# Gated cross-attention with routed experts on one core: queries, keys and values as three fp32r products of split operands, the row maxima transposed into the projections' banks, and the first expert tiles and late tile table in other places

## The chip, the core and the metric

The kernel runs on one core of a Trainium2 chip. The metric is the device time in microseconds (us) of one execution; lower is better. Engines are named as in the profile: PE is TensorE (PEld its weight loads), DVE is VectorE, ACT is ScalarE, POOL is GpSimd, SP is SyncE, which here only issues DMAs.

## What is computed

```python
# x: 64 x 128 x 256, ctx: 64 x 128 x 256, 16 heads of 16, E = 8 experts of 256 -> 512 -> 256, two per token
q = heads(layernorm(x) @ Wq + bq)
k, v = heads(ctx @ Wkv + bkv)
a = softmax(q @ k.T / 4 + mask) @ v
x = x + tanh(g_xattn) * (merge(a) @ Wp + bp)
n = layernorm(x)
p = softmax((n @ Wg + bg) / 5)
gates = top_2(p) / sum(top_2(p))
x = x + tanh(g_ffn) * sum_e gates[e] * (gelu(n @ W1[e] + b1[e]) @ W2[e] + b2[e])
```

All inputs and outputs are fp32.

## The kernel before

The work is written out by hand, one instruction stream for each engine, tied by semaphores. It has two phases that overlap by a little.

**Attention** goes over 16 groups of 4 batches (512 tokens). A turn `t` has 8 units `w`, two for each batch of group `t`, and each unit is half of the heads of a batch. In unit `w` PE computes `scores(u, s)`: for unit `u` the scores with queries on the rows (L1158, into `psS`), from which DVE takes the row maxima (`row_max`, L795), and for unit `s`, five units behind, the scores with keys on the rows and the maxima taken off (L1165, into `psT`), which ACT turns into exponentials `pT` (`exps`, L639). `scores` of one unit waits for the maxima (`nm_rdy`) and the exponentials (`p_rdy`) of the unit before. Around that, each turn has work for other groups: for the next group (`ahead`) keys, queries and values (L1238, L1245, L1254) and the transposes of the normalized x (L1224); for the group after it the transposes of the context (L1217); for the group two behind (`tail`) the transposes of the normalized sum (L1231), the router (L1263) and the ranks (L1271 to L1276). All these results go through two PSUM banks in turn, `psW`, in the order of the list `W_PLAN`: the job at place n may start once the job at place n-2 has been read out (`bank_free`). The maxima are transposed (`max_transposed`, L1194) into another bank, `psA`, which the output projection (`project`, L1202) and the residual (`residual`, L820) use too, so it also waits for `x1_rdy`, which `residual` gives. ACT copies the transposed maxima out (`max_out`, L644) and SP sends them into `q_a`. In odd units PE weights the values (`values_weighted`, L1181).

DVE does in a turn, in this order around its `row_max`: the sum of the layer (`residual`, L820, and its statistics, L826), the transposes of the attended values (`turned`, L801; `normalize`, L808 and L813), in unit 1 `normal_x1` (L849, the bias `nb` with which ACT then normalizes 4 batches in L669) and `destinations` (L902 to L906), the routing in units 3 to 7 (`gates`, L883 to L890, in unit 7). POOL normalizes x (L537), adds a bias (L546), scatters the routed rows (L553) and splits W2 (L558, `w_lo`, in eight turns).

**Experts** run over 71 tiles of 256 routed rows (`TILES`). For a tile PE transposes its rows into `psW` (`tile_transposed`, L1332), computes `hidden` (L1347: 24 products of 256 columns, as three fp32r products of split operands) and `expert_out` (L1361, 24 more). One loop body `tile(i, k)` on PE is `hidden` of tile j+1, the transposes of tile j+2, `expert_out` of tile j. DVE splits the transposed rows (`x_out`: `xe_hi` L1037, `xe_lo` L1039), the gelu's output (`h_out`, L1054) and W1 (`first_weights`, L1047) and writes `y` (`y_out`, L1064 and L1068). ACT does gelu (L744, L745) and the upper part of W1 (L731). POOL adds `y` to the output with indirect DMAs (L598), SP loads the tiles (L461). The last group's routing is done between the first twelve tiles (`last_group`), whose own table (`early_table`) leaves that group out; the other tiles follow a late table (`late_counts`, `late_rows_of`, `late_table`, L961 to L981 and L922 to L933), for which SP then writes eight pad blocks (L476) before it loads tile 12.

## Time and profile before

| | us |
|---|---|
| median of 3 runs | 1092.81 (1089.83 to 1092.94) |
| profiled execution | 1091.77 |
| its span, first to last instruction | 1090.0 |
| PE busy in the span | 1013.9 (93%) |
| DVE busy | 822.3 (75%) |
| ACT busy | 582.1 (53%) |
| POOL busy | 571.6 (52%) |

Times in the rows are us from the span's start. Attention runs from about 41 to 605, the experts from 605 to 1082. In a row of the timeline stand the start, the length, the engine, the line, the operation with its output and inputs, how many instructions are merged, and in brackets how long the engine was idle before it and what ended that. PE's matmuls are pipelined, so starts say more than lengths. A fp32 product counts as two matmul records, an fp32r one as one. PEclk is the granted clock: 1.00 is 2.4 GHz, 0.50 is 1.2 GHz.

### The profile page before, as it was taken

The page shows a single profiled execution, that of the slowest core. Times are in us where ns is not written, and L with a number is a line of the kernel's source. Part 1 is how long each engine was busy: PE and PEld are TensorE (multiplying, and loading weights), DVE is VectorE, ACT ScalarE, POOL GpSimd, SP SyncE. Part 2 cuts the span into 40 slices and gives each one's busy share as a digit, 9 for nine tenths or more (in the row PEclk, how much of TensorE's full clock was granted, in tenths as well). Part 3 has the DMA queues.
Part 4 walks back from the last instruction along what each step waited for, and adds up shares of the span by engine and source line. Part 5 has one row for each costly group of instructions (what it writes and reads, how often), then busy time and mean ns, then how long its engine had stood idle before and what let it go on. Part 6 is the DMA issues. An engine that isn't in the chain of part 4 may idle for free.

```text
span 1090.0 us, 32324 instructions
## 1 busy us (share of the span) xinstructions
PE 1013.9 (93%) x11440; PEld 859.1 (79%) x11441; DVE 822.3 (75%) x2071; ACT 582.1 (53%) x1119; POOL 571.6 (52%) x453
## 2 busy tenths in 40 slices
PE   2899999999999999999988696899999999999994
PEld 1567777777777777777666696899999999999993
DVE  0257877898778877788686678688888888888882
ACT  1255555555555545555433563466665666666661
POOL 7333365656656455454243354656555555655554
PEclk9999999999999999999976798899999999999997
DMA  5444355645555445454363243745555555554553
GB/s 122 118 125 92 96 167 164 172 101 139 168 163 148 100 113 149 139 145 97 78 200 130 91 71 62 185 79 94 85 82 97 81 92 84 88 91 82 93 75 38
DMA packets 115580, 122.55 MB, mean 112 GB/s; under 512 B 22416, under 2 KB 100880, under 8 KB 115472
## 3 DMA queue, kind: packets, MB, share of 16 engines
q1 hardware_dynamic: 84048, 83.82, 29.3%
q0 software_dynamic: 26592, 36.46, 19.4%
q8 instruction: 73, 1.20, 0.5%
q10 hardware_dynamic: 4832, 0.79, 0.4%
q14 instruction: 35, 0.29, 0.1%
HBM read 56.12 MB, written 47.60 MB: 95 GB/s over the span
## 4 chain that ended last, share of the span: by engine, by line
PE 77%; DVE 7%; DMA 5%; issue 4%; POOL 2%; SPq 1%; ACT 1%; ACTq 1%; DVEq 0%; POOLq 0%
PE psX L1347 14%; PE psP L1361 14%; PE psX L1158 11%; PE psW L1245 6%; PE psP L1181 6%; PE psP L1202 5%; PE psW L1238 5%; PE psW L1254 5%; DMA out<-y,xt 4%; PE psW L1263 2%; PE psW L1332 2%; PE psX L1165 2%; PE psW L1224 2%; PE psP L1194 1%; DVE nm L795 1%
## 5 line engine op out<-in xcount | busy, mean ns | idle before, releaser
L598 POOL DMA_INDIRECT out<-y,xt x142 | 252.7, 1780 | 204.1 <-DMA out<-y,xt 118.1
L744 ACT ACTIVATE hT<-psX,b1s 128x256 f32<-128x256 f32 x284 | 138.0, 486 | 173.3 <-PE psX L1347 172.2
L639 ACT ACTIVATE pT<-psX 128x1024 f32<-128x1024 f32 x128 | 130.7, 1021 | 148.0 <-PE psX L1165 148.0
L795 DVE TENSOR_REDUCE nm<-psX 128x8 f32<-128x1024 f32 x128 | 156.4, 1222 | 54.8 <-PE psX L1158 52.0
L1347 PE MATMUL psX<-xe_hi,w1s_hi 128*128 128x256 f32 x568 | 165.4, 291 | 15.4 <-DVE xe_lo L1039 15.4
L1361 PE MATMUL psP<-w_hi,h_hi 128*128 x568 | 165.1, 291 | 0.0
L1347 PE MATMUL psX<-xe_hi,w1s_lo 128*128 128x256 f32 x568 | 162.8, 287 | 0.0
L1347 PE MATMUL psX<-xe_lo,w1s_hi 128*128 128x256 f32 x568 | 162.8, 287 | 0.0
L553 POOL DMA_INDIRECT routed_rows<-rows,dest_no x128 | 128.0, 1000 | 63.8 <-issue 34.6
L1361 PE MATMUL psP<-w_lo,h_hi 128*128 x568 | 159.6, 281 | 0.0
L1361 PE MATMUL psP<-w_hi,h_lo 128*128 x568 | 159.2, 280 | 0.0
L1158 PEld LDWEIGHTS psX<-k_a,q_a 17*128 17x128 f32 x2048 | 125.4, 188 | 42.3 <-issue 31.1
L1158 PE MATMUL psX<-k_a,q_a 17*128 17x128 f32 x2048 | 150.1, 285 | 8.1 <-DVE nm L795 4.8
L1165 PE MATMUL psX<-q_a,k_a 18*128 18x128 f32 x2048 | 152.4, 288 | 0.9 <-ACT pT L639 0.9
L745 ACT ACTIVATE h_hi<-psX,b1s 128x256 fp32r<-128x256 f32 x284 | 138.8, 489 | 0.0
L1165 PEld LDWEIGHTS psX<-q_a,k_a 18*128 18x128 f32 x2048 | 127.4, 190 | 2.5 <-ACT pT L639 1.5
L1347 PEld LDWEIGHTS psX<-xe_hi,w1s_hi 128*128 128x128 f32 x568 | 111.0, 195 | 18.2 <-DVE xe_lo L1039 16.8
L528 POOL TENSOR_SCALAR var_eps<-mv 128x4 f32<-128x4 f32 x32 | 8.5, 266 | 219.8 <-DVE mv L831 115.7
L1347 PEld LDWEIGHTS psX<-xe_hi,w1s_lo 128*128 128x128 f32 x568 | 111.1, 196 | 0.0
L1347 PEld LDWEIGHTS psX<-xe_lo,w1s_hi 128*128 128x128 f32 x568 | 111.0, 195 | 0.0
L1361 PEld LDWEIGHTS psP<-w_lo,h_hi 128*128 128x128 f32 x568 | 107.7, 190 | 0.0
L1361 PEld LDWEIGHTS psP<-w_hi,h_hi 128*128 128x128 f32 x568 | 107.5, 189 | 0.0
(179 smaller groups left out, 2106.2 us busy)
## 6 DMA issues: line engine op xcount, KB each, us to landing
xt<-routed_rows SPq DMA_DIRECT2D x71, 272.0 KB, 3.0
cg<-in_ctx SPq DMA_DIRECT2D x16, 512.0 KB
xg<-in_x SPq DMA_DIRECT2D x16, 512.0 KB
k_a<-k_d SPq DMA_DIRECT2D x128, 64.0 KB, 2.4
q_a<-q_d SPq DMA_DIRECT2D x128, 64.0 KB, 2.4
xr<-in_x SPq DMA_DIRECT2D x16, 512.0 KB, 5.4
out<-xr SPq DMA_DIRECT2D x16, 512.0 KB
q_a<-m_sb SPq DMA_DIRECT2D x256, 2.0 KB
```

Of the source, the lines that this page charges most:

```text
L553: pool.indirect_dma_start(x_rows, bass.IndirectOffsetOnAxis(ap=dest_no[:, g % 2, k, b:b + 1], axis=0), rows[:, g % 2, b, :], None).then_in ...
L598: pool.indirect_dma_start(out, bass.IndirectOffsetOnAxis(ap=xt[:, k, a_, ID:ID + 1].bitcast(U32), axis=0), y[:, k % 2, a_, :], None, compu ...
L639: act.activation(pT[:, s % 3].rearrange("p i j k -> p (i j k)"), psT.rearrange("p i n -> p (i n)"), ACT.Exp).then_inc(p_rdy, 1)
L744: act.activation(hT[:, m], h, ACT.Gelu, bias=b1s[:, k % 2, m:m + 1])
L745: ins = act.activation(h_hi[:, k % 2, m], h, ACT.Gelu, bias=b1s[:, k % 2, m:m + 1])
L795: dve.tensor_reduce(nm[:, n % 2, 0:NH].rearrange("p (j i) -> p i j", i=STRIPS)[:, 2 * hf:2 * (hf + 1)], psS.rearrange("p i (j k) -> p i j ...
L1158: ins = pe.matmul(psS[:, i, j * P:(j + 1) * P], q_a[row:row + DH + 1, g % 2, j, at], k_a[row:row + DH + 1, g % 2, j, at], start=True, stop ...
L1165: ins = pe.matmul(psT[:, i, j * P:(j + 1) * P], k_a[row:row + DH + 2, gs % 2, j, at], q_a[row:row + DH + 2, gs % 2, j, at], start=True, st ...
L1181: ins = pe.matmul(psO[ROWS * i:ROWS * i + DH + 1, j * P:(j + 1) * P], v_a[:, g % 2, b, QUADS * i + j], pT[:, (2 * n + i // 2) % 3, i % 2, ...
L1245: ins = pe.matmul(w_bank("q", g, c), wq[:, k, c * P:(c + 1) * P], xT[:, k], start=(k == 0), stop=(k == KC - 1))
L1347: ins = pe.matmul(bank[2 * s + q][:, (m % 2) * TR:(m % 2 + 1) * TR], w[:, s, c, m * P:(m + 1) * P], xs[:, s, c], start=(c == 0 and n == 0) ...
L1361: ins = pe.matmul(psP[:, k % 2, a * D:(a + 1) * D], hs[:, k % 2, m, a * P:(a + 1) * P], w[:, bass.ds(e, 1), m].rearrange("p e n -> p (e n) ...
```

## The change

1. Keys, queries and values are each computed as three fp32r products of split operands in place of one fp32 product. ACT's copies of the transposed context and x now write the upper part (`cT_hi`, `xT_hi`), and DVE subtracts to get the lower part (`ctx_low`, `x_low`: four more DVE instructions a turn), which gives the semaphores `cT_ev` and `xT_ev` that ACT gave before. Wkv and Wq are split once at the start.
2. The transposed maxima go into the `psW` banks, as jobs of `W_ORDER`; `max_transposed` no longer waits for `x1_rdy`. The plan is changed: both keys in unit 0, the transposes of x in units 1 and 2.
3. The first expert tile starts inside the last turn (t = 16): its transposes in unit 6, its `hidden` in unit 7. In the expert phase `xe_hi` is written by ACT (`tile_hi`) between the two halves of the gelu, no longer by DVE.
4. The last group's routing stands up to two tiles earlier, its scatter after tiles 3 and 4 in place of 6 and 7, and the late table is cut in seven parts, one in each half tile from tile 4 on.
5. The rows of b2 are loaded with W1, late in attention, since they now share memory with the attention phase.

```diff
         W_PLAN = (
-            (("next", "k", 0), ("next", "xT", 0)),
-            (("next", "xT", 1),),
-            (("next", "k", 1), ("tail", "x2T", 0)),
+            (("next", "k", 0), ("next", "k", 1)),
+            (("next", "xT", 0),),
+            (("next", "xT", 1), ("tail", "x2T", 0)),
...
+        for t in TURNS:
+            for w, plan in enumerate(W_PLAN):
+                if max_batch(t, w) is not None:
+                    W_ORDER.append(("mT", max_batch(t, w), 0))
+                W_ORDER += [(what, t + WHOSE[whose], c) for whose, what, c in plan if 0 <= t + WHOSE[whose] < NG]
...
             for j in range(NE):
                 add_tile(j // RING, j % RING)
-                if j == 6:
+                if j == 3:
                     scatter(LAST, range(0, G))
-                if j == 7:
+                if j == 4:
                     scatter(LAST, range(G, TOP * G))
...
             def x_out(g, c):
                 act.wait_ge(w_full, W_NO["xT", g, c] + 1)
-                act.activation(xT[:, c], w_bank("xT", g, c), ACT.Copy).then_inc(xT_ev, 1)
+                act.activation(xT_hi[:, c], w_bank("xT", g, c), ACT.Copy).then_inc(xT_hi_rdy, 1)
...
+            def tile_hi(i, k):
+                j = i * RING + k
+                act.wait_ge(xe_rdy.handle, xe_rdy.at(j, 1))
+                act.activation(xe_hi[:, k % 2].rearrange("p c n -> p (c n)"), psW[:, 0], ACT.Copy).then_inc(xh_rdy.handle, 1)
...
+            def x_low(g, c):
+                dve.wait_ge(xT_hi_rdy, KC * g + c + 1)
+                dve.tensor_tensor(xT_lo[:, c], w_bank("xT", g, c), xT_hi[:, c], ALU.subtract).then_inc(xT_ev, 1)
...
+                    if w == 1 and has_ahead:
+                        x_low(ahead, 0)
+                    if w == 2 and has_ahead:
+                        x_low(ahead, 1)
+                    if w == 7 and has_after:
+                        ctx_low(after, 0)
+                        ctx_low(after, 1)
...
-            def max_transposed(t, w, n):
+            def max_transposed(n):
+                bank_free("mT", n, 0)
                 pe.wait_ge(nm_rdy, 2 * n + 2)
...
-                projected = min(G * (t - 1) + w // 2, NB)
-                if projected > 0:
-                    pe.wait_ge(x1_rdy, projected)
-                pe.transpose(psA[:, 0:P], nm[:, n % 2], ident[:]).then_inc(mT_rdy, 1)
+                pe.transpose(w_bank("mT", n, 0)[:, 0:P], nm[:, n % 2], ident[:]).then_inc(w_full, 1)
...
                 for k in range(KC):
-                    ins = pe.matmul(w_bank("k", g, c), wkv[:, k, c * P:(c + 1) * P], cT[:, k], start=(k == 0), stop=(k == KC - 1))
+                    for n, (w, cs) in enumerate(((wkv_hi, cT_hi), (wkv_lo, cT_hi), (wkv_hi, cT_lo))):
+                        ins = pe.matmul(w_bank("k", g, c), w[:, k, c * P:(c + 1) * P], cs[:, k], start=(k == 0 and n == 0), stop=(k == KC - 1 and n == 2))
```

How the change moves work on ACT in units 1 and 2 of a turn with a `tail`. Before (pT are the exponentials, xT the transposed x, rows the normalized sum of the group two behind, m_sb the maxima):

```order
L639 ACTIVATE pT<-psX 128x1024
L652 ACTIVATE xT<-psW 128x512
L669 ACTIVATE rows<-xr,nb,rstd 128x256 x4
L639 ACTIVATE pT<-psX 128x1024
L644 ACTIVATE m_sb<-psP 16x128
L677 ACTIVATE k_d<-psW,bqk 128x512
L656 ACTIVATE x2T<-psW 128x512
```

The same place on ACT after:

```order
L650 ACTIVATE pT<-psX 128x1024
L663 ACTIVATE xT_hi<-psW 128x512
L680 ACTIVATE rows<-xr,nb,rstd 128x256 x4
L650 ACTIVATE pT<-psX 128x1024
L655 ACTIVATE m_sb<-psW 16x128
L663 ACTIVATE xT_hi<-psW 128x512
L667 ACTIVATE x2T<-psW 128x512
```

The list is of the same length; unit 1 now has the first half of x where it had the second, and m_sb is read from `psW`. On DVE, from the row maxima of unit 1 to those of unit 2, before (nb is what ACT's rows wait for):

```order
L795 TENSOR_REDUCE nm<-psX 128x2x4
L849 SCALAR_TENSOR_TENSOR nb<-mv,rstd 128x4
L850 CAST rows<-token 128x4
L851 TENSOR_SCALAR token<-token 128x4
L902 TENSOR_TENSOR one<-one,slot 128x32
```

And after:

```order
L820 TENSOR_REDUCE nm<-psX 128x2x4
L876 TENSOR_TENSOR xT_lo<-psW,xT_hi 128x512
L882 SCALAR_TENSOR_TENSOR nb<-mv,rstd 128x4
L883 CAST rows<-token 128x4
L884 TENSOR_SCALAR token<-token 128x4
```

One subtraction now stands ahead of nb. On DVE in unit 7, after:

```order
L820 TENSOR_REDUCE nm<-psX 128x2x4
L872 TENSOR_TENSOR cT_lo<-psW,cT_hi 128x512 x2
L916 TENSOR_TENSOR logit<-one,top 128x32
L917 TENSOR_TENSOR pick<-one,top 128x32
L918 TENSOR_REDUCE nlmax<-prob 128x4
```

The two subtractions of the context stand between the maxima of unit 7 and the gates; before, the gates followed the maxima at once.

## Rows read from the trace of the kernel before

**Rows 1.** A window of the experts: length, then PE, PEld, DVE, ACT, POOL, PEclk
```profile
800.00:900.00 100.00, 100.00 (x844) 99.76 (x844) 84.27 (x147) 63.58 (x144) 56.02 (x33) 1.00 0.54 87
```

**Rows 2.** Timeline of DVE: row maxima of unit 0 in turns 2 and 15
```profile
101.00 1.23 DVE L795 TENSOR_REDUCE nm<-psX 128x8 f32<-128x1024 f32 x1 [0.15 <-PE psX L1158]
...
543.21 1.21 DVE L795 TENSOR_REDUCE nm<-psX 128x8 f32<-128x1024 f32 x1
```

**Rows 3.** Timeline of PE, turn 8: units 1 and 3 to 7
```profile
307.58 0.38 PE L1158 MATMUL psX<-k_a,q_a 17*128 17x128 f32 x2
...
314.66 0.38 PE L1158 MATMUL psX<-k_a,q_a 17*128 17x128 f32 x2
...
320.09 0.38 PE L1158 MATMUL psX<-k_a,q_a 17*128 17x128 f32 x2
...
321.51 1.94 PE L1245 MATMUL psW<-xT,wq 128*128 128x512 f32 x4
323.30 1.89 PE L1254 MATMUL psW<-wkv,cT 128*128 128x256 f32 x8
325.12 0.38 PE L1158 MATMUL psX<-k_a,q_a 17*128 17x128 f32 x2
...
330.00 0.38 PE L1158 MATMUL psX<-k_a,q_a 17*128 17x128 f32 x2
...
333.37 0.38 PE L1158 MATMUL psX<-k_a,q_a 17*128 17x128 f32 x2
```

**Rows 4.** Timeline of DVE, turn 8: nb, then row maxima of units 5, 7 and the next 0
```profile
309.93 0.15 DVE L849 SCALAR_TENSOR_TENSOR nb<-mv,rstd 128x4 f32<-128x4 f32 x1
...
326.32 1.23 DVE L795 TENSOR_REDUCE nm<-psX 128x8 f32<-128x1024 f32 x1 [0.99 <-PE psX L1158]
...
334.58 1.23 DVE L795 TENSOR_REDUCE nm<-psX 128x8 f32<-128x1024 f32 x1
...
339.39 1.21 DVE L795 TENSOR_REDUCE nm<-psX 128x8 f32<-128x1024 f32 x1
```

**Rows 5.** Timeline of ACT, turn 8, units 1 and 2
```profile
310.38 0.60 ACT L652 ACTIVATE xT<-psW 128x512 f32<-128x512 f32 x1 [0.51 <-PE psW L1224]
310.87 2.06 ACT L669 ACTIVATE rows<-xr,nb,rstd 128x256 f32<-128x256 f32 x4
312.84 1.00 ACT L639 ACTIVATE pT<-psX 128x1024 f32<-128x1024 f32 x1
313.74 0.25 ACT L644 ACTIVATE m_sb<-psP 16x128 f32<-16x128 f32 x1
```

**Rows 6.** A group of DVE from 750 to 1050: busy us, mean ns, idle before
```profile
L1039 DVE TENSOR_TENSOR xe_lo<-psW,xe_hi 128x512 fp32r<-128x512 f32 x48 | 33.2, 692 | 1.7
```

**Rows 7.** Timeline of all engines, turn 8, unit 7
```profile
335.01 2.35 POOL L558 TENSOR_TENSOR w_lo<-w2s,w_hi 128x1024 fp32r<-128x1024 f32 x1
...
335.72 1.69 DVE L883 TENSOR_TENSOR logit<-one,top 128x32 f32<-128x32 f32 x1
```

**Rows 8.** Timeline of PE: queries at the lower clock, and an idle stretch in turn 15
```profile
525.35 3.44 PE L1245 MATMUL psW<-xT,wq 128*128 128x512 f32 x4
...
544.99 0.38 PE L1158 MATMUL psX<-k_a,q_a 17*128 17x128 f32 x2 [1.68 <-DMA q_a<-m_sb]
```

**Rows 9.** Window right behind that idle stretch, columns as in rows 1
```profile
545.90:548.30 2.40, 2.40 (x47) 1.61 (x41) 2.25 (x8) 1.35 (x2) 1.28 (x2) 0.50 0.37 121
```

**Rows 10.** Timeline of all engines over the first twelve tiles
```profile
610.10 0.58 PE L1347 MATMUL psX<-xe_hi,w1s_hi 128*128 128x256 f32 x1 [4.44 <-DVE xe_lo L1039]
...
671.60 0.47 ACT L744 ACTIVATE hT<-psX,b1s 128x256 f32<-128x256 f32 x1 [7.91 <-PE psX L1347]
...
680.01 9.40 SPq L476 DMA_DIRECT2D routed_rows<-pad_rows  x8
...
683.60 0.47 ACT L744 ACTIVATE hT<-psX,b1s 128x256 f32<-128x256 f32 x1 [7.89 <-PE psX L1347]
...
701.61 0.66 PE L1332 MATMUL psW<-ident,xt 128*128 128x128 f32 x4 [3.45 <-DMA xt<-routed_rows]
```

More of the change, by code:

```diff
@@ L700, in _ @@
                         keys_out(ahead, 0)
+                        keys_out(ahead, 1)
+                    if w == 1 and has_ahead:
                         x_out(ahead, 0)
-                    if w == 1 and has_ahead:
-                        x_out(ahead, 1)
                     if w == 1 and has_tail:
@@ L1364, in expert_out @@
                 ins.then_inc(y_rdy.handle, 1)
+            pe.wait_ge(const, 4)
+            for t in TURNS:
+                ahead, after, tail = t + 1, t + 2, t - 2
+                has_ahead, has_after, has_tail = 0 <= ahead < NG, 0 <= after < NG, 0 <= tail < NG
+                for w in range(UNITS):
+                    if t == 0 and w == 0:
+                        pe.wait_ge(const, 8)
+                        pe.wait_ge(bv_rdy, 1)
+                        for c in range(KC):
+                            ins = pe.matmul(psA[:, 0:D], bv_b[:, c], wp[:, c], start=(c == 0), stop=(c == KC - 1))
+                        ins.then_inc(bvp_rdy, 1)
+                    if 0 <= t < NG or st_unit(t, w) is not None:
+                        scores(UNITS * t + w if 0 <= t < NG else None, st_unit(t, w))
+                    if max_batch(t, w) is not None:
+                        max_transposed(max_batch(t, w))
+                    if w == 3 and has_tail:
+                        x1_transposed(tail, 1)
+                    if pv_batch(t, w) is not None:
+                        values_weighted(pv_batch(t, w))
+                    if w == 0 and has_ahead:
+                        if t == -1:
+                            pe.wait_ge(wqkv_lo, 2)
+                        keys(ahead, 0)
+                        keys(ahead, 1)
+                    if w == 1 and has_ahead:
+                        x_transposed(ahead, 0)
+                    if w == 2 and has_ahead:
+                        x_transposed(ahead, 1)
+                    if w == 2 and has_tail:
+                        x1_transposed(tail, 0)
+                    if w == 4 and has_ahead:
+                        queries(ahead, 0)
+                        values(ahead, 0)
+                    if w == 5 and has_ahead:
+                        queries(ahead, 1)
+                    if w == 6 and has_tail:
+                        ranks(tail)
+                    if w == 6 and t == NG:
+                        pe.wait_ge(hi_rdy, E)
+                        pe.wait_ge(lo_rdy, E)
+                        pe.wait_ge(*emptied(SHARED - 1))
+                        pe.wait_ge(*emptied(SHARED - 2))
+                        tile_transposed(0, 0)
+                    if w == 7 and t == NG:
+                        hidden(0, 0)
+                    if w == 6 and has_ahead:
+                        values(ahead, 1)
+                    if w == 7 and has_after:
+                        ctx_transposed(after, 0)
+                        ctx_transposed(after, 1)
+                    if proj_batch(t, w) is not None:
+                        project(proj_batch(t, w))
+                    if w == 3 and has_tail:
+                        router(tail)
```

423 lines of the change are left out of this document (200 added, 223 removed).

## The prediction

> **What bounds the kernel now.** I read the windows by stage first. From 800 to 900 us PE is busy all the time at the full clock, with 844 records, and DVE 84 of 100 us [rows 1]: the experts are bound by PE, a product of 256 columns takes 100 / 844 = 0.118 us, and a tile, with its 48 products and 4 transposes, 52 x 0.118 = 6.16 us. In attention a turn takes 34.02 us on average ((543.21 - 101.00) / 13) [rows 2]. PE looks full there too, but DVE is close behind: from the maxima of unit 5 to those of unit 7 and on to the next unit 0 it works almost without a pause [rows 4]. Between the two stages PE waits: 4.44 us ahead of the first expert product, 3.45 us for tile 12, and ACT's two waits of 7.9 us for PE show two tiles that took 683.60 - 671.60 = 12.00 us in place of 6.16 [rows 10].
>
> **PE's own work in a turn.** Two fp32 products of 512 columns take 323.30 - 321.51 = 1.79 us, four of 256 columns 325.12 - 323.30 = 1.82 us [rows 3]. After the change the first are six fp32r products. Each costs at least 0.213 us (512 columns at 2.4 GHz) and at most 2 x 0.118 = 0.237 us [rows 1]; I take 0.225, so 1.35 us. The second are twelve of 0.118, 1.42 us. A turn has four of the first kind and two of the second: 4 x 0.44 + 2 x 0.40 = 2.56 us less. That would be all if PE alone set the turn, so I walked one turn (turn 8) through the new order, with S1 to S7 the starts of its units.
>
> **Units 1 and 2.** One subtraction takes 0.69 us [rows 6]; a turn has four, 2.8 us more of DVE. The first half of x now stands in unit 1 where the second stood. That copy began at 310.38 - 307.58 = 2.80 us after S1 and took 0.60 [rows 3, 5]. So `xT_lo` runs from 3.4 to 4.1, and nb, which stood at 309.93 - 307.58 = 2.35 [rows 4], comes at 4.1. Queued behind it on DVE are the destinations, the residual and the maxima of unit 2; behind it on ACT are rows (312.84 - 310.87 = 1.97 us), the exponentials (0.90) and m_sb (0.25) [rows 5]: 4.25 + 1.97 + 0.90 + 0.25 = 7.4. The transposed maxima now hold one of the two shared banks until m_sb is read, and the transposes of the sum of the group behind, 0.55 us, want that bank. So unit 3 starts at about S1 + 8.05, where it started at 314.66 - 307.58 = 7.08 [rows 3]: 1.0 us later, though PE has 2.3 us less to do in these two units. PE stands idle for some 2 us from S1 + 5.5.
>
> **Units 3 to 5.** Unit 3 is PE's own (router, projection) and keeps its 5.43 us. Unit 4 goes from 5.03 to 5.03 - 0.44 - 0.40 - 0.1 = 4.1 us, the 0.1 for the wait on the residual. Unit 5 goes from 4.88 to 4.44 [rows 3].
>
> **Units 6 to 0.** In unit 6 the second values now want the bank of the transposed maxima: scores and exponentials start about 1.2 us after a unit does (326.32 - 325.12) [rows 3, 4], plus 1.15 for exponentials and m_sb, so at 2.4; with 1.42 for the products the unit takes 3.9, where it took 3.37 [rows 3]. Units 5 and 6 together stay at 8.3 (8.25 before). DVE's way from the maxima of unit 5 to those of unit 7 is 334.58 - 326.32 = 8.26 [rows 4], unchanged. In unit 7 the context's first half reaches ACT's copy as x did in unit 1, ready 3.4 us after S7, at S5 + 11.7; two subtractions end at S5 + 13.1. The gates follow. Before, their first instruction took 1.69 us and ended at 337.41, just as POOL's `w_lo` did (335.01 + 2.35 = 337.36) [rows 7]; from its end to the maxima of unit 0 it was 1.98 us [rows 4]. After, the gates start at 325.12 + 13.1 = 338.2, when POOL is done, so that 1.5 us goes: 13.1 + 0.2 + 2.0 = 15.3 for the maxima of unit 0 (14.3 before) and S1 at 16.6 (16.5 before). The Trainium skill, SBUF — State Buffer, section Who interferes with whom, says that a DVE instruction with two SBUF inputs contends with a GpSimd one that reads SBUF; the subtractions have one input in PSUM and would be free by it. By that rule, the gates' row agrees.
>
> **The turn.** 16.6 + 8.05 + 5.43 + 4.1 = 34.2 us, at the full clock, against 34.02. The saving of PE is spent on waits. What comes on top is the clock. After an idle stretch of 1.68 us PE's granted clock was 0.50, the 1.2 GHz level [rows 8, 9], and queries that fell into such a stretch took 3.44 us in place of 1.94: 1.5 us [rows 3, 8]. The new idle stretch in unit 2 of each turn is as long, with transposes alone around it, and unit 3 behind it is PE's own. I cannot say that each turn is hit; between none and one and a half hits a turn lie 0 and 2.2 us. I take 1.5: a turn of 35.7, 1.7 us longer, times 13 turns (2 to 14) = **+22 us**, with bounds -2.5 x 13 = -33 (the waits overrated, PE alone counts) and 2.6 x 13 = +34.
>
> **Start and turns 0 and 1.** Splitting the weights puts a subtraction of 1024 and one of 512 columns (two and one times 0.69) and two copies before the first keys, about 4 us; the queries wait for POOL's normalized x anyway. Turns 0 and 1 have no group behind them, so part of the 2.56 us is kept. Together **-1 us**, bounds -5 and +4.
>
> **The lead-in of the experts.** The first `hidden` no longer waits for the end of turn 16: the 4.44 us wait goes, and about 1 us of weights with it, but the projection of the last batch and its residual now stand behind it: -5 (bounds -2, -7). The two long tiles lose 2 x (12.00 - 6.16) = 11.7 us, since the late table is cut up and `xe_hi` (0.69) leaves DVE; but the same instructions now fill DVE in tiles 2 to 7, and the exponential brings ACT two table loads: +3 given back (bounds 1 and 6). The wait for tile 12, 3.45, ends later than the table by the pad blocks, 9.40 us of SP's queue [rows 10], and a load. The table comes out half a tile later in the order and PE is there earlier, so some 2 us of it stay: -1.5 (bounds 0, -3). More DMAs of b2 on SP in turn 15 are hidden behind waits for `v_rdy`. Sum: -5 - 11.7 + 3 - 1.5 = -15.2, with the slow clock behind the stalls **-16 us**, bounds -8 and -21.
>
> **Steady tiles.** PE remains the bound at 6.16 us. DVE loses 0.69 us a tile, ACT gains 0.6 between the gelu's halves, on 64% busy time [rows 1]; the lower part is ready more than 1 us before `hidden` wants it. Nothing.
>
> **Sum.** The profiled execution took 1091.77 us, 1.0 below the median. 1091.8 + 22 - 1 - 16 = 1096.8, so **1097 us**.
>
> **Rivals.**
> 1. *The clock holds.* The idle stretches are there, but PE keeps 2.4 GHz: a turn of 34.2, 13 x 0.2 = +2.6; 1091.8 + 3 - 1 - 16 = 1078 us. For it: an idle stretch of this kind does not always bring the clock down. Against it: it would have to hold 13 times. It would be faster.
> 2. *PE alone sets the turn.* DVE's and ACT's queues catch up, 2.0 of the 2.56 us come through: 13 x -2 - 17 = -43, 1049 us. Against it: nb and m_sb stand on a chain in which no engine is free.
> 3. *The lead-in gives nothing back while the turns grow.* The scatter after tiles 3 and 4 puts eight indirect DMAs into POOL's queue between adds; `y_out` waits for an add two tiles before, and DVE, with the table's parts, stands behind `y_out`. From about 6 us of backlog on PE stops. The gain is -5 then: 1091.8 + 22 - 1 - 5 = 1108 us, slower.
> 4. *The edits do not do what they say*: if a product of fp32r of 512 columns ran at half the rate (0.45 us), the saving would turn into 24 x 0.22 = 5 us more a turn for the keys and queries, over 1140 us. Nothing in the trace speaks for it.
>
> **Chances.** Forecast (1089 to 1104) 0.42; rival 1 (1070 to 1089) 0.28; rival 2 0.10; rival 3 0.14; the rest 0.06. The range leaves out most of rival 2 and the far end of 3: 1066 to 1109. Cases of both signs hold most of the chance, so the likeliest's own range stands beside it, 1089 to 1104. About 0.3%, 3.3 us, can be told from no change; within the forecast 0.12 lies that near to 1092.8, 0.28 above, 0.02 below. Faster 0.02 + 0.27 + 0.10 + 0.01 = 0.40, same 0.17, slower 0.28 + 0.14 + 0.01 = 0.43.
>
> **What would show it.** Row maxima of unit 0 more than 35 us apart, PE idle about 2 us in unit 2 until ACT's m_sb, a granted clock below 1.00 in most turns, DVE waiting about 1 us for `cT_hi` in unit 7, the gates' first instruction at 0.2 us. In the lead-in: gelu starts no more than 7.5 us apart up to tile 11, and the first expert product about 5 us nearer to the end of turn 15. The forecast is wrong if PE's clock is at 1.00 in turns 2 to 14, or if the turns are under 34 us.

## The result: 34 us slower, and the profile after

| | before | after |
|---|---|---|
| median | 1092.88 us | 1126.89 us (1121.24 to 1130.17) |
| ratio | | 1.0317, 95% interval 1.0281 to 1.0353 |
| profiled run: time, span | 1091.77, 1090.0 us | 1121.24, 1119.5 us |
| mean granted clock | 0.960 | 0.935 |
| start to the maxima of turn 2 | 101.00 us | 102.12 us |
| 13 turns, 2 to 14 | 442.21 us (34.02 each) | 486.23 us (37.40 each) |
| from turn 15 to the end | 546.8 us | 531.2 us |

The last three rows add up to the span: +1.1, +44.0, -15.6 make the +29.5 us of the two profiled runs (the profiled run of after is the fastest of its four and has the highest clock, 0.935 where the others have 0.927 to 0.930, so the medians lie 34 apart). They are read from the same marks as [rows 2], the row maxima of unit 0 in turns 2 and 15, in DVE's timeline of the changed kernel, with the windows of its steady tiles as in [rows 1] below:

```profile
102.12 1.23 DVE L820 TENSOR_REDUCE nm<-psX 128x8 f32<-128x1024 f32 x1 [0.22 <-PE psX L1207]
...
588.35 1.21 DVE L820 TENSOR_REDUCE nm<-psX 128x8 f32<-128x1024 f32 x1
```

```profile
800.00:900.00 100.00, 100.00 (x851) 100.00 (x850) 75.33 (x131) 74.34 (x162) 63.59 (x34) 1.00 0.55 90
```

So the lead-in gave what was forecast (-16) and the turns cost twice what was forecast (+44 in place of +22).

**Turn 8**, the turn that the prediction walked, in PE's timeline after the change: the starts of units 1 to 7, of unit 0 and of the next unit 1, as in [rows 3], and the transposes of the sum with the router.

```profile
329.86 0.38 PE L1207 MATMUL psX<-k_a,q_a 17*128 17x128 f32 x2 [0.16 <-issue]
...
333.41 0.38 PE L1207 MATMUL psX<-k_a,q_a 17*128 17x128 f32 x2
...
337.26 0.66 PE L1275 MATMUL psW<-ident,rows 128*128 128x128 f32 x4 [1.99 <-ACT m_sb L655]
337.85 0.38 PE L1207 MATMUL psX<-k_a,q_a 17*128 17x128 f32 x2
...
343.06 1.85 PE L1310 MATMUL psW<-wg,x2T 128*128 128x8 f32 x16
344.84 0.38 PE L1207 MATMUL psX<-k_a,q_a 17*128 17x128 f32 x2
...
350.57 0.38 PE L1207 MATMUL psX<-k_a,q_a 17*128 17x128 f32 x2
...
355.12 0.38 PE L1207 MATMUL psX<-k_a,q_a 17*128 17x128 f32 x2
...
367.68 0.38 PE L1207 MATMUL psX<-k_a,q_a 17*128 17x128 f32 x2 [0.24 <-issue]
```

The idle stretch of unit 2 is there, 1.99 us, and it ends with ACT's m_sb, as the walk had it. It stands in all of the turns 2 to 14, at 1.98 or 1.99. What follows it is in the windows of the same turn (after the two numbers of the window: PE, PEld, DVE, ACT, POOL busy with their records, granted clock, DMA share, GB/s):

```profile
334.00:338.50 4.50, 2.52 (x53) 1.99 (x49) 4.29 (x14) 4.16 (x8) 2.43 (x3) 1.00 0.69 241
338.60:341.90 3.30, 3.30 (x52) 2.34 (x46) 1.96 (x5) 2.22 (x3) 2.42 (x3) 0.50 0.36 89
342.00:345.20 3.20, 3.20 (x37) 2.98 (x36) 0.22 (x2) 0.13 (x1) 2.59 (x3) 1.00 0.83 305
345.60:348.70 3.10, 3.10 (x23) 2.49 (x19) 3.07 (x4) 1.40 (x3) 2.21 (x1) 0.50 0.13 46
349.00:352.00 3.00, 3.00 (x57) 2.70 (x60) 2.90 (x7) 1.45 (x3) 0.00 (x0) 1.00 0.08 21
```

PE is busy throughout from 337.26 on, but the clock is at 1.2 GHz twice: right behind the idle stretch, and again behind the router of unit 3. Seen in windows of 0.5 us, the 13 turns have 21 such slow stretches, most of 3.4 us; the kernel before had 3. In the turns 3 and 13 the clock held, at 1.00 throughout, in spite of the same idle stretch. These turns took 34.64 and 34.69 us, ten of the others 37.2 to 40.7 us and turn 14, the last, 35.5. Turn 3 gives the walk without the clock:

```profile
144.38 0.38 PE L1207 MATMUL psX<-k_a,q_a 17*128 17x128 f32 x2 [0.16 <-issue]
...
152.38 0.38 PE L1207 MATMUL psX<-k_a,q_a 17*128 17x128 f32 x2
...
157.81 0.38 PE L1207 MATMUL psX<-k_a,q_a 17*128 17x128 f32 x2
162.00 0.38 PE L1207 MATMUL psX<-k_a,q_a 17*128 17x128 f32 x2
```

From S1 to S3 8.00 us (forecast 8.05), unit 3 5.43 (5.43), unit 4 4.19 (4.1). The rest of the 34.64 is 17.0 (16.6).

**The chain into m_sb**, DVE and then ACT in turn 8, to be held against [rows 4, 5]: nb stands behind `xT_lo`, which waited for ACT's upper half; ACT stood idle for nb, then ran rows, exponentials and m_sb. nb came 4.03 us after S1 (forecast 4.1). The last row of DVE belongs to unit 4 and is read further down, under contention.

```profile
333.28 0.69 DVE L876 TENSOR_TENSOR xT_lo<-psW,xT_hi 128x512 fp32r<-128x512 f32 x1 [0.51 <-ACT xT_hi L663]
333.89 0.15 DVE L882 SCALAR_TENSOR_TENSOR nb<-mv,rstd 128x4 f32<-128x4 f32 x1
...
345.39 2.47 DVE L892 TENSOR_TENSOR logit<-logit,nlmax 128x32 f32<-128x32 f32 x1
```

```profile
334.07 2.08 ACT L680 ACTIVATE rows<-xr,nb,rstd 128x256 f32<-128x256 f32 x4 [0.83 <-DVE nb L882]
336.06 1.00 ACT L650 ACTIVATE pT<-psX 128x1024 f32<-128x1024 f32 x1
336.96 0.25 ACT L655 ACTIVATE m_sb<-psW 16x128 f32<-16x128 f32 x1
```

**The lead-in**, timeline of all engines, for [rows 10]: the first expert product, the start of tile 11's gelu, the pad blocks and the last long wait for a load.

```profile
646.85 0.58 PE L1347 MATMUL psX<-xe_hi,w1s_hi 128*128 128x256 f32 x1 [1.68 <-DVE xe_lo L1028]
...
707.80 0.39 PE L1347 MATMUL psX<-xe_hi,w1s_hi 128*128 128x256 f32 x1 [1.77 <-DVE xe_lo L1028]
...
717.74 9.28 SPq L485 DMA_DIRECT2D routed_rows<-pad_rows  x8
...
729.78 0.48 ACT L721 ACTIVATE hT<-psX,b1s 128x256 f32<-128x256 f32 x1 [1.17 <-PE psX L1347]
...
734.89 1.12 PE L1332 MATMUL psW<-ident,xt 128*128 128x128 f32 x4 [3.71 <-DMA xt<-routed_rows]
```

From the mark of turn 15 to the first product it is 58.5 us, before 66.9: 8.4 less. From there to tile 11's gelu 82.9 us, before 86.7 (610.10 to 696.76): 3.7 less. From there to the end 389.7, before 393.2: 3.5 less, and the steady tiles have it: from tile 12's gelu to tile 70's it is 354.9 us, before 358.3. The windows say the same: 851 products in 100 us in place of 844 are 0.05 us a tile, times 59 tiles 3 us (an estimate, as a few records may be missing).

### The profile page after: what moved, and what is told of

It reads as the page before. It is cut to its first block, busy times and chain, and to the rows that moved or that the text cites. A ratio compares the mean times of both kernels' runs of the same rounds, so it can differ in the third digit from the quotient of the medians.

```text
span 1119.5 us, 32959 instructions
## 1 busy us (share of the span) xinstructions
PE 1011.6 (90%) x11696; PEld 902.9 (81%) x11697; DVE 825.9 (74%) x2066; ACT 630.5 (56%) x1192; POOL 587.1 (52%) x453
## 4 chain that ended last, share of the span: by engine, by line
PE 75%; ACT 7%; DVE 5%; SPq 5%; issue 4%; DMA 3%; ACTq 1%; DVEq 1%; POOL 0%; POOLq 0%
PE psX L1347 16%; PE psP L1361 15%; PE psX L1207 10%; PE psP L1230 6%; PE psP L1246 4%; PE psW L1291 4%; PE psW L1283 4%; PE psW L1301 4%; SPq L401 3%; ACT rows L680 3%; ACT pT L650 3%; PE psW L1310 2%; PE psW L1332 2%; PE psW L1275 2%; PE psX L1214 2%
## 5 line engine op out<-in xcount | busy, mean ns | idle before, releaser
L607 POOL DMA_INDIRECT out<-y,xt x142 | 267.1, 1881 | 168.2 <-DMA out<-y,xt 125.0
L721 ACT ACTIVATE hT<-psX,b1s 128x256 f32<-128x256 f32 x284 | 135.6, 477 | 100.5 <-PE psX L1347 97.8
L1207 PE MATMUL psX<-k_a,q_a 17*128 17x128 f32 x2048 | 155.2, 291 | 14.9 <-DVE nm L820 7.2
L1207 PEld LDWEIGHTS psX<-k_a,q_a 17*128 17x128 f32 x2048 | 129.5, 192 | 45.2 <-issue 27.9
L1214 PE MATMUL psX<-q_a,k_a 18*128 18x128 f32 x2048 | 155.5, 292 | 1.4 <-ACT pT L650 1.4
L1043 DVE TENSOR_TENSOR h_lo<-hT,h_hi 128x512 fp32r<-128x512 f32 x142 | 97.9, 690 | 34.9 <-ACT h_hi L722 34.5
```

What stands on the lines that cost most here:

```text
L607: pool.indirect_dma_start(out, bass.IndirectOffsetOnAxis(ap=xt[:, k, a_, ID:ID + 1].bitcast(U32), axis=0), y[:, k % 2, a_, :], None, compu ...
L721: act.activation(hT[:, m], h, ACT.Gelu, bias=b1s[:, k % 2, m:m + 1])
L1043: dve.tensor_tensor(h_lo[:, k % 2, 2 * q:2 * q + 2], hT[:, 2 * q:2 * q + 2], h_hi[:, k % 2, 2 * q:2 * q + 2], ALU.subtract).then_inc(h_spl ...
L1207: ins = pe.matmul(psS[:, i, j * P:(j + 1) * P], q_a[row:row + DH + 1, g % 2, j, at], k_a[row:row + DH + 1, g % 2, j, at], start=True, stop ...
L1214: ins = pe.matmul(psT[:, i, j * P:(j + 1) * P], k_a[row:row + DH + 2, gs % 2, j, at], q_a[row:row + DH + 2, gs % 2, j, at], start=True, st ...
```

## The experiments

The question was first which of the parts costs the time, then what brings the slow clock. In each kernel I read three things: the mean distance of the maxima of unit 0 over the turns 2 to 14, the turn where the granted clock was 1.00, and the number of slow stretches in these 13 turns. The last three columns come from one profiled execution of each kernel. The mean granted clock of all executions of a kernel bears out the main steps: 0.927 to 0.935 after, 0.952 to 0.967 in filled, 0.939 to 0.952 in router_pad, 0.945 to 0.958 in nb_max, 0.957 to 0.967 in nb_max_router. The counts of nb_max and nb_fill are from executions at the ends of their ranges (0.945, the lowest of eleven, and 0.969, the highest of six).

| kernel | median, us | ratio to before, 95% | mean turn | turn at full clock | slow stretches |
|---|---|---|---|---|---|
| before | 1092.9 | | 34.02 | 34.02, from turn 9 on 33.2 to 33.5 | 3 |
| after | 1126.9 | 1.028 to 1.035 | 37.40 | 34.65 | 21 |
| lead_alone | 1080.8 | 0.981 to 0.992 | 33.98 | 34.02, from turn 9 on 33.2 to 33.4 | 3 |
| fp32_back | 1108.3 | 1.008 to 1.017 | 36.25 | 35.37 | 7 |
| max_apart | 1096.8 | 0.998 to 1.006 | 34.84 | 34.27 | 4 |
| filled | 1097.1 | 0.999 to 1.005 | 35.19 | 34.64 | 5 |
| own_max | 1103.3 | 1.005 to 1.012 | 35.71 | 34.90 | 7 |
| nb_first | 1088.2 | 0.994 to 0.999 | 34.50 | 33.85 | 6 |
| low_small | 1084.8 | 0.988 to 0.994 | 33.92 | 33.1 to 34.2 | 6 |
| ctx_split | 1098.4 | 1.005 to 1.008 | 35.63 | none seen | 19 |
| max_first | 1091.6 | 0.994 to 1.001 | 34.88 | 33.66 | 10 |
| nb_max | 1084.6 | 0.990 to 0.996 | 34.07 | 33.17 | 8 |
| nb_fill | 1079.0 | 0.987 to 0.994 | 33.94 | 33.86 | 1 |
| nb_max_fill | 1079.6 | 0.986 to 0.992 | 34.17 | 33.16 | 8 |
| router_pad | 1117.7 | 1.018 to 1.032 | 37.06 | 35.33 | 12 |
| nb_max_router | 1084.1 | 0.988 to 0.995 | 34.07 | 33.86 | 2 |

In the kernel before, turns at the full clock are of two lengths. Up to turn 8 POOL's `w_lo` stands beside the gates' first instruction, which takes 1.69 us [rows 7]; from turn 9 on that instruction takes 0.18 us, and the turns 9, 11 and 13 took 33.2 to 33.5 us. The changed kernel has 34.64 and 34.69 in the turns 3 and 13, so against the later turns its walk is 1.3 us longer, not 0.6. The row of DVE before, turn 9:

```profile
369.74 0.18 DVE L883 TENSOR_TENSOR logit<-one,top 128x32 f32<-128x32 f32 x1
```

### Which part costs the time

**lead_alone**: attention as before, the new lead-in.

```diff
-            for n, (w, cs) in enumerate(((wkv_hi, cT_hi), (wkv_lo, cT_hi), (wkv_hi, cT_lo))):
+            ins = pe.matmul(w_bank("k", g, c), wkv[:, k, c * P:(c + 1) * P], cT[:, k], ...)
-        pe.transpose(w_bank("mT", n, 0)[:, 0:P], nm[:, n % 2], ident[:])
+        pe.transpose(psA[:, 0:P], nm[:, n % 2], ident[:])
```

> The changed kernel with its attention turns as they were before (fp32 products, maxima in the bank of the projection, the old order of the shared banks); only the new lead-in of the experts is left. Theory A: the lead-in is worth what the two traces show from the row maxima of unit 0 in turn 15 to the end (546.8 us before, 531.2 after), whatever the turns do: 1092.9 - 15.6 = 1077 us, with turns of 34.0 us. Rival B: part of it only came because the slower turns left SP, ACT and POOL more room: 1083 us or more.

Measured: 1080.8 us, 13 us faster than the runs of before beside it (1093.8). The turns are those of before to 0.04 us; from turn 15 to the end it is 534.4 us, 12.4 less than before. That lies between the two theories' figures: most of the 15.6 is there whatever the turns do, and some 3 us may belong to the slower turns, which no run shows. The two parts of the change are thus separate in the main: the lead-in gains, the turns lose.

**fp32_back** takes back the fp32r products and their subtractions alone, **max_apart** the shared banks and the new order alone (with the order, the two subtractions of x go one unit forward).

```diff
 # fp32_back
-            for n, (w, xs) in enumerate(((wq_hi, xT_hi), (wq_lo, xT_hi), (wq_hi, xT_lo))):
+            ins = pe.matmul(w_bank("q", g, c), wq[:, k, c * P:(c + 1) * P], xT[:, k], ...)
 # max_apart
-                    W_ORDER.append(("mT", max_batch(t, w), 0))
-            (("next", "k", 0), ("next", "k", 1)),
-            (("next", "xT", 0),),
-            (("next", "xT", 1), ("tail", "x2T", 0)),
+            (("next", "k", 0), ("next", "xT", 0)),
+            (("next", "xT", 1),),
+            (("next", "k", 1), ("tail", "x2T", 0)),
```

> The changed kernel with single fp32 products for queries, keys and values again, without the subtractions on DVE; the maxima stay in the shared banks and the new order stays. Theory A (the slow clock comes from the idle stretch of 1.99 us in unit 2, which is there because nb stands behind x_low): rows start about 1 us earlier and the stretch shrinks to about 1 us, the clock holds in most turns, a turn takes 34.5 to 35.5 us, the kernel 1083 to 1096 us. Rival B (the shared banks alone bring stretch and slow clock): turns of 37 us or more, 1120 us or more.

> The changed kernel with the three fp32r products, but the maxima in the bank of the projection and the order of the shared banks as before, so that no job stands between m_sb and the transposes of the sum. Theory A (idle stretch, then slow clock): no idle stretch of over 1 us in unit 2, granted clock 0.98 or more in turns 3 to 12, turns of 33.0 to 34.5 us, 1064 to 1083 us. Rival B (the fp32r products themselves bring the clock down, or the four subtractions on DVE set the turn): turns of 35.5 us or more, 1096 us or more.

Measured: 1108.3 and 1096.8 us. Neither part alone is harmless, and neither brings the 37.4 us. With fp32 products and shared banks PE waits 1.04 us in unit 2 and 0.87 in unit 6 for m_sb, and the full-clock turn is 35.37 us, 1.35 over the 34.02 before: this is what the shared banks and the new order cost together. The slow stretches are 7, not 21, and all of them start behind the router, none right behind the stretch of 1.04 us. Its time of 1108 us is between theory A's range and rival B's figure. With fp32r products and the maxima apart there is no wait for m_sb in unit 2, the full-clock turn is 34.27, and the clock is held in most turns: theory A on the clock, but the time came out at rival B's edge. PE has less to do, yet the turn is no shorter than before: the products' saving went into waits, 1.39 us in unit 0 and 1.11 in unit 2 for the residual, which DVE writes. The row of PE, in unit 0 of turn 9:

```profile
351.54 0.30 PE L1241 MATMUL psP<-ident,nm 128*128 128x128 f32 x1 [1.39 <-DVE xr L843]
```

Before, this wait for the residual was 0.62 us: the subtractions of the context stand in front of the residual on DVE, and the maxima want the bank that it reads. The shared bank takes this wait away; own_max shows what that is worth.

**own_max** puts only the maxima back and keeps the new order.

```diff
-                    W_ORDER.append(("mT", max_batch(t, w), 0))
-        pe.transpose(w_bank("mT", n, 0)[:, 0:P], nm[:, n % 2], ident[:])
+        pe.transpose(psA[:, 0:P], nm[:, n % 2], ident[:])
```

> The changed kernel with only the transposed maxima back in the bank of the projection; the new order of the shared banks (both keys in unit 0, both halves of x in units 1 and 2) and the fp32r products stay. Theory A (the shared bank makes the stretch): the transposes of the sum wait for the normalized rows alone, which end about 1 us ahead of m_sb, so the stretch in unit 2 shrinks from 1.99 to about 1.0 us, the clock holds in most turns, turns of 34.2 to 35.0 us, 1084 to 1098 us. Rival B (the new order makes it, since it takes the second keys out of unit 2): a stretch of 1.5 us or more and the slow clock stay, turns of 36.5 us or more, 1112 us or more.

Measured: 1103.3 us, 7 slow stretches, full-clock turn 34.90. The wait for m_sb in unit 2 is gone, as theory A had it; in its place PE waits 1.39 us in unit 0 and 1.13 in unit 2 for the residual. So the time lies between the two, and the turn at the full clock is even 0.25 us longer than in the changed kernel: what the shared bank saves in waits for the residual is a little more than what it costs in waits for m_sb, as long as the clock holds.

**low_small** (max_apart with short subtractions) and **ctx_split** (lead_alone with the context alone split) ask how much DVE's queue sets.

```diff
-   dve.tensor_tensor(cT_lo[:, c], w_bank("cT", g, c), cT_hi[:, c], ALU.subtract)
+   n = G * P if g < 2 else 8
+   dve.tensor_tensor(cT_lo[:, c, 0:n], w_bank("cT", g, c)[:, 0:n], cT_hi[:, c, 0:n], ALU.subtract)
```

```diff
 # lead_alone -> ctx_split
-            ins = pe.matmul(w_bank("k", g, c), wkv[:, k, c * P:(c + 1) * P], cT[:, k], ...)
+            for n, (w, cs) in enumerate(((wkv_hi, cT_hi), (wkv_lo, cT_hi), (wkv_hi, cT_lo))):
```

> The kernel max_apart with the four subtractions of a turn cut from 512 to 8 columns (from the third group on; it leaves out most of the lower parts of context and x), so that DVE has 4 x 0.6 = 2.4 us less a turn while PE has the same products. Theory A (DVE's queue sets the turn of max_apart, 34.27 us at the full clock with PE busy for 31.6): turns of 32.0 to 33.0 us at the full clock, the kernel 17 to 29 us faster than max_apart, 1068 to 1080 us. Rival B (waits for ACT, POOL or transfers set it): turns of 33.9 us or more, 1092 us or more.

> The kernel lead_alone with keys and values in three fp32r products, queries in fp32: PE has 1.7 us less a turn (2 x 0.44 + 2 x 0.40), DVE the two subtractions of the context, 1.4 us more. Theory A (DVE sets the turn as soon as PE is relieved, and each subtraction is paid in full): turns of 33.8 to 34.3 us, within 4 us of lead_alone's 1080.8 us. Rival B (DVE hides two subtractions, only all four are too many): turns of 33.0 to 33.5 us, 1068 to 1075 us, the fastest of all.

Measured: low_small 1084.8 us, 12 less than max_apart, with full-clock turns of 33.6 us in the mean. A short subtraction took 0.17 us in place of 0.69, so DVE was given back 4 x 0.52 = 2.1 us, not 2.4, and 0.7 of it reach the turn: DVE's work is a part, and the rest is waits that stay (for the residual 1.11 and 0.62 us in turn 5, and for ACT's upper halves). Both theories missed. ctx_split missed both as well: 1098.4 us. At 34.96 us a turn with one slow stretch, and 36.72 with two, its turn at the full clock would be 33.2 to 33.5 (an estimate from these two and from the 1.5 us that one costs in nb_first), within rival B's; but no turn was without a slow stretch. It has the wait of 1.39 us in unit 0 in each turn and a slow stretch behind it in every second one, and a slow stretch behind the router in all 13.

### Whether the idle stretch brings the slow clock

**filled**: twelve useless products in the stretch.

```diff
+                    if w == 2 and has_tail and has_ahead:
+                        pe.wait_ge(x1_rdy, G * (t - 1) + 1)
+                        for f in range(12):
+                            pe.matmul(psA[:, 0:D], cT_hi[:, 0, 0:P], wkv_hi[:, 0, 0:D], start=True, stop=True)
                     if w == 2 and has_tail:
                         x1_transposed(tail, 0)
```

> The changed kernel with 12 more fp32r products of 256 columns (12 x 0.118 = 1.42 us) in unit 2 of each turn, into the bank of the projection once the residual has read it and overwritten by the next projection; they stand in the idle stretch ahead of the transposes of the sum. Theory A (it is the idle stretch that brings the slow clock, and the slow clock costs 3.2 us a turn in units 3 and 4): the clock holds, turns of 34.2 to 34.8 us, 1126.9 - 13 x 2.9 = 1089 us (1082 to 1095), faster by adding work. Rival B (the slow clock comes from elsewhere, such as the router's small products): turns stay at 37.4 us, 1127 us or some us more.

Measured: 1097.1 us, 30 us faster than the changed kernel by adding 12 x 0.118 = 1.4 us of work a turn. PE's timeline and windows in turn 8:

```profile
322.25 1.69 PE L1397 MATMUL psP<-wkv_hi,cT_hi 128*128 128x256 f32 x12 [0.35 <-DVE xr L845]
323.89 0.66 PE L1275 MATMUL psW<-ident,rows 128*128 128x128 f32 x4
```

```profile
322.00:325.00 3.00, 2.75 (x32) 2.43 (x36) 2.93 (x6) 2.73 (x6) 2.30 (x3) 1.00 0.71 247
325.00:330.00 5.00, 5.00 (x84) 4.38 (x78) 2.18 (x5) 2.63 (x4) 3.78 (x5) 1.00 0.64 198
```

Behind the transposes, where the changed kernel had 0.50, the clock is at 1.00. The turn at the full clock is 34.64 us as in turn 3 of the changed kernel, so the filling changed nothing else. 5 slow stretches are left, one in each third turn or so, behind the router: theory A, 2 us over the end of its range.

**nb_first** shortens the stretch instead: one line is moved.

```diff
+                    if w == 1 and has_tail:
+                        normal_x1(tail)
                     if w == 1 and has_ahead:
                         x_low(ahead, 0)
```

> The changed kernel with nb (0.15 us of DVE) ahead of x_low of unit 1 in DVE's queue, nothing else. Theory A (a chain nb, rows, exponentials, m_sb ends the stretch): rows start some 0.7 us earlier, the stretch in unit 2 goes from 1.99 to about 1.2 us, the clock falls less often; turns of 34.3 to 36.5 us, 1087 to 1115 us. Rival B (the chain's start is set by ACT or POOL, not by DVE's order): stretch and turns as they are, 1127 us.

Measured: 1088.2 us, 39 us faster than the changed kernel. The timeline of all engines in turn 8:

```profile
315.41 0.14 DVE L882 SCALAR_TENSOR_TENSOR nb<-mv,rstd 128x4 f32<-128x4 f32 x1
...
315.86 2.06 ACT L680 ACTIVATE rows<-xr,nb,rstd 128x256 f32<-128x256 f32 x4
...
319.04 0.66 PE L1275 MATMUL psW<-ident,rows 128*128 128x128 f32 x4 [1.04 <-ACT m_sb L655]
```

nb no longer holds ACT up, the idle stretch is 1.04 us, and the full-clock turn loses 0.8 us (34.65 to 33.85). The 13 turns lose 38 us: 10 through the shorter turn, 27 through the clock. One slow stretch costs (35.39 - 33.85) = 1.5 us, two (36.95 - 33.85) = 3.1, as the prediction priced one (1.5). Of the 6 that are left, 2 follow the idle stretch and 4 the router.

**max_first** shortens the same stretch from the other end, **nb_max** has both moves, **nb_fill** is nb_first with 6 products, placed as in filled.

```diff
+                    if max_batch(t, w) is not None and w in (2, 6):
+                        max_out(max_batch(t, w))
                     if st_unit(t, w) is not None:
                         exps(st_unit(t, w))
```

> The changed kernel with m_sb ahead of the exponentials in ACT's queue in units 2 and 6, nothing else. Theory A (the shared bank is held through ACT's exponentials, and the idle stretch they make brings the slow clock): m_sb comes right behind the rows, the stretch in unit 2 goes from 1.99 to about 1.1 us, that in unit 6 from 0.87 to about 0.3, the clock falls rarely, turns of 33.0 to 34.5 us, 1070 to 1093 us. Rival B (the later exponentials hold the next unit's scores up and the stretch only moves): turns of 36.5 us or more, 1113 us or more.

> Both moves together: nb ahead of x_low on DVE, and m_sb ahead of the exponentials on ACT in units 2 and 6. Theory A: hardly any stretch is left in unit 2 (0.1 us) and 0.3 us in unit 6; full-clock turns go from nb_first's 33.85 to 32.5 to 33.3 us, no slow clock in most, 1062 to 1079 us, faster than the kernel before and than lead_alone. Rival B (DVE's queue sets nb_first's turn already): full-clock turns of 33.7 us or more, 1080 us or more.

> The kernel nb_first (stretch of 1.03 us in unit 2, 6 slow stretches of the clock in 13 turns) with 6 more products of 256 columns in that stretch, as in filled, 0.7 us of them. Theory A (any idle stretch of PE of about 1 us can still bring the clock down): no or nearly no slow stretches, turns of 33.9 us throughout, 1077 to 1083 us. Rival B (the clock falls at about the same rate for another reason): 1088 us, as nb_first.

Measured: 1091.6, 1084.6 and 1079.0 us. max_first: stretch 1.08 us, full-clock turn 33.66; the time is theory A's, at its upper end, as 10 slow stretches are left, more than "rarely". nb_fill: one slow stretch in 13 turns, nearly all turns at 33.9 us, theory A, and 0.9% faster than before. It took away slow stretches behind the router too, though its products stand ahead of the router; why is not shown. nb_max was half a miss: the full-clock turn went down to 33.17 us as forecast, with no wait of PE over 0.7 us, but there were 8 slow stretches, all behind the router, and 1084.6 us in place of at most 1079. No idle stretch of over 0.7 us stands ahead of these.

### Whether the router has a share of its own

```diff
                     if w == 2 and has_tail:
                         x1_transposed(tail, 0)
+                    if w == 2 and has_tail and has_ahead:
+                        pe.wait_ge(x1_rdy, G * (t - 1) + 1)
+                        for f in range(5):
+                            pe.matmul(psA[:, 0:D], cT_hi[:, 0, 0:P], wkv_hi[:, 0, 0:D], start=True, stop=True)
```

> The kernel nb_max (8 slow stretches of the clock in 13 turns, all behind the router of unit 3, with no wait of PE over 0.7 us in a turn) with 5 more products of 256 columns behind the first transposes of the sum in unit 2, where PE waits 0.67 us for DVE's maxima. Theory A (what PE does in units 2 and 3 as a whole, waits and small products, brings the clock down, and large products in between keep it up): at most 3 slow stretches, full-clock turns of 33.2 to 33.4 us, 1070 to 1077 us, the fastest of all. Rival B (behind the router it falls whatever stands ahead): 6 or more slow stretches and 1084 us.

Measured: 1079.6 us, but 8 slow stretches as ahead of it: on the clock rival B. The time is 5 us below nb_max's, with intervals that overlap (0.986 to 0.992 and 0.990 to 0.996); these 5 us stay open. In the two profiled executions (1089.9 and 1080.3 us) the difference is not in the 13 turns (442.9 and 444.2 us) but ahead of them (106.6 and 100.0 us to the maxima of turn 2) and behind them (538.6 and 534.4 us), where the kernels are alike.

**router_pad** and **nb_max_router** put six large products between the router's.

```diff
                     for k in range(KC):
                         ins = pe.matmul(w_bank("logits", g, 0)[:, b * E:(b + 1) * E], x2T[:, k, b * P:(b + 1) * P], wg[:, k], ...)
+                    for f in range(2 if b < G - 1 and g < LAST - 2 else 0):
+                        pe.matmul(w_bank("logits", g, 0)[:, D:2 * D], cT_hi[:, 0, 0:P], wkv_hi[:, 0, 0:D], start=True, stop=True)
```

> The changed kernel with 6 more products of 256 columns (0.71 us) between the router's products of the four batches in unit 3 of turns 2 to 14, into an unused half of the router's own bank; the idle stretch of 1.99 us in unit 2 stays. Theory A (the router's small products bring the second slow stretch): the first slow stretch stays, the second goes in most turns, turns of 36.7 us (34.65 + 0.5 + 1.5), 1110 to 1120 us. Rival B (both come from the idle stretch ahead): two slow stretches a turn stay, and the turn is 0.4 to 1.4 us longer, 1132 to 1145 us.

> The kernel nb_max (full-clock turn 33.17 us, 8 slow stretches in 13 turns, all behind the router) with the same 6 products between the router's. Theory A (the router's small products have a share of their own): at most 2 slow stretches in 13 turns; the full-clock turn grows by 0.4 to 0.7 us; 1078 to 1083 us. Rival B (they have none): 6 or more slow stretches, 1089 to 1094 us.

Measured: 1117.7 us and 12 slow stretches in router_pad, of which 11 follow the idle stretch of unit 2 and one the router; in the changed kernel 10 of 21 followed the router. PE's timeline and the windows in turn 8:

```profile
336.20 0.66 PE L1275 MATMUL psW<-ident,rows 128*128 128x128 f32 x4 [1.99 <-ACT m_sb L655]
...
342.00 0.51 PE L1310 MATMUL psW<-wg,x2T 128*128 128x8 f32 x4
342.36 0.48 PE L1313 MATMUL psW<-wkv_hi,cT_hi 128*128 128x256 f32 x2
```

```profile
336.80:340.20 3.40, 3.40 (x53) 2.73 (x56) 2.82 (x6) 2.14 (x4) 2.52 (x3) 0.57 0.36 107
340.20:344.00 3.80, 3.80 (x46) 3.40 (x39) 0.00 (x0) 0.94 (x1) 2.89 (x4) 0.94 0.76 272
344.00:348.00 4.00, 4.00 (x53) 3.58 (x53) 3.31 (x6) 1.99 (x4) 2.73 (x2) 1.00 0.11 38
```

The idle stretch of 1.99 us and the slow stretch behind it stay, the one behind the router is gone: theory A. That the padding only shifted the router in time is ruled out: behind a first slow stretch of 3.4 us, the router begins 3.8 to 4.6 us after the start of that stretch in eight turns of the changed kernel, each with a second slow stretch, and 3.9 to 4.75 us after it in nine turns of router_pad, none with a second one. In nb_max_router the slow stretches go from 8 to 2, theory A again; the padding costs 0.7 us a turn (33.86 for 33.17), about what it saves, so the time stays at 1084 us, over theory A's 1083. This count alone would prove little, as nb_fill has one slow stretch at the same turn length without the padding. The two slow stretches of a turn have two causes: the idle stretch the first, the router's eight fp32 products of 8 columns (16 records) the second. In the changed kernel the second came nearly each time, in the kernel before, with the same router, 3 times in 13, in ctx_split 13 times. What decides in which turns the router is hit stays open. The hits come in patterns (each third turn in filled), so the count of a kernel can also move with the length of its turns.

## Why the prediction was wrong

It said 1097 us (1066 to 1109), and it is 1127. Point by point:

- **The walk at the full clock** held in the main. Units 1 to 4 came out to 0.1 us, and the wait for m_sb in unit 2, forecast as some 2 us, was 1.99. From S5 to the next S1 it was 17.0 us in place of 16.6. So a turn without slow clock takes 34.65, not 34.2: 13 x 0.45 = 6 us of the miss.
- **The clock** is the step that failed: "I take 1.5: a turn of 35.7", with "none and one and a half hits" as its bounds. The price of one hit was right (1.5 us, in nb_first), the number was not: two in most turns, 21 in 13, so that the turns took 2.75 us more than at the full clock, 13 x (2.75 - 1.5) = 16 us of the miss. The idle stretch was seen as the only cause. The router stood in the same walk ("is PE's own and keeps its 5.43 us"), and it brings a slow stretch of its own, which router_pad took away with the idle stretch still there. The trace before held the sign: its three slow stretches start 1.3 to 1.4 us behind the start of the router's last product, with PE busy all the time ahead of them, and the queries of [rows 8], from which the price of 1.5 us was read, lie in one of them. The router in turn 14 before, and the windows ahead of and behind the drop:

```profile
522.05 1.85 PE L1263 MATMUL psW<-wg,x2T 128*128 128x8 f32 x16
```

```profile
518.00:525.00 7.00, 7.00 (x125) 6.02 (x123) 3.33 (x9) 2.69 (x4) 5.48 (x6) 1.00 0.35 123
525.10:528.40 3.30, 3.28 (x5) 1.62 (x6) 3.20 (x7) 1.28 (x3) 2.46 (x2) 0.50 0.15 48
```

- The upper bound for the turns, 2.6 us x 13 = 34, was below the measured 44. The sum's range took no notice that both misses, a longer walk and a second hit, could come together.
- **Rival 1**, the clock holds, is what the turns 3 and 13 show, and 11 others don't. **Rival 2**, PE alone sets the turn, is refuted: low_small relieves DVE of 2.1 us and 0.7 come through, and no kernel with split products went under 33.07 us at the full clock in the turns 2 to 13, where this rival had 32.0 (turn 14, which has less to do, is left out). **Rival 4** is refuted too: a product of 512 columns took 0.23 us (start to start 328.38 - 328.15).
- **The lead-in**: sum right (-15.6 for -16), terms not. The first product came 8.4 us nearer (forecast 5). The two tiles of 12 us are gone, but up to tile 11 only 3.7 us were won where 8.7 were forecast. The starts of the gelus from tile 7 to tile 9 lie 8.2 and 7.8 us apart, over the 7.5 that I had set, with PE waiting 1.77 and 1.42 us for `xe_lo`, which stands on DVE between the parts of the late table: 7.9 won there, not 11.7. From tile 0's gelu to tile 7's it is 51.5 us, before 46.6: 4.9 given back, not 3, most of it between tile 0 and 1 (9.4 us, before 5.4). The wait for tile 12, from which 1.5 us were to go, grew from 3.45 to 3.71. The steady tiles, forecast at nothing, gave 3.4. That the sum came out right is luck. Rival 3, that nothing comes back, is out.
- **Start and turns 0 and 1**: +1.1 in place of -1, within the bounds. The same start took 100.0 us in nb_max_fill and 106.6 in nb_max, so one profile each can't tell this term.
- **Contention**: the gates' first instruction took 0.18 us, as forecast; before, that was so from turn 9 on, so only the turns up to 8 had something to win. Its place was taken by another: the subtraction of the router's maximum on DVE took 2.45 us (median of 16) where it had taken 0.19. It now meets POOL's addition of the bias to xr, 345.43 to 347.81 us in turn 8; in turn 3, at the full clock, it took 0.19. In turn 8 PE did not wait for it (it has no idle time from 337.26 to 356.8), so it cost nothing there. In turn 9, whose second part ran at the full clock, PE did wait, 0.88 us, for the maxima behind it on DVE, which fits the 37.2 us that this turn took with a single slow stretch; no run takes the addition away. The Trainium skill, SBUF — State Buffer, section Who interferes with whom, says that a DVE instruction with two SBUF inputs contends with a GpSimd one that reads SBUF. The trace agrees: 2.45 us for the instruction with two SBUF inputs, beside POOL's addition, 0.19 without it, while the subtractions of the context, with one input in PSUM, took 656 to 693 ns in all 32 cases, some beside POOL's `w_lo`. Two lines of code in the changed kernel, with their count and the shortest, median and longest duration in ns:

```profile
L892 DVE TENSOR_TENSOR logit<-logit,nlmax x16: 191/2450/2533, 122.2 to 671.3; 128x32 f32<-128x32 f32 x16
...
L872 DVE TENSOR_TENSOR cT_lo<-psW,cT_hi x32: 656/686/693, 20.8 to 550.1; 128x512 fp32r<-128x512 f32 x32
```

## What to carry to other kernels

An idle stretch of TensorE is priced by what follows it: here the slow clock cost more than the wait itself, and 0.15 us of VectorE work moved ahead of one subtraction gave 39 us back, some 27 of them through the clock. When a change takes work from TensorE, count each place of the loop at which the clock can fall, the stretches of small products too, and price them together, times the turns. And ask of each new instruction what is queued behind it before asking how long it takes.
